# A selective scan and a gated feed-forward on eight cores: norm statistics moved from VectorE to ScalarE, and the stages placed anew

## The chip, the cores and the metric

The kernel runs on all eight NeuronCores of one Trainium2 chip. Each core takes four of the 32 sequences (rows of the batch, numbered 0 to 3 here; "rows two to four" are 1 to 3), and no core waits for another. The metric is the device time of the slowest core, in microseconds (us). A core has TensorE (PE, matrix products), VectorE (DVE), ScalarE (ACT, activations), GpSimd (POOL) and SyncE (SP, which here only issues DMAs). They run side by side and meet at semaphores.

## What is computed

One block on `x` of 32 x 512 x 256, in float32: a norm, then a Mamba layer and a feed-forward on the same normed input, both added to `x`.

```python
xn = layernorm(x)                                  # no gain
# Mamba, on a second layernorm of xn with gain and shift:
xi, z = split(ln2(xn) @ W_in)                      # 512 channels each
xc = silu(causal_conv4(xi) + conv_b)
dt_lo, B, C = split(xc @ W_xp, [16, 32])
delta = softplus(dt_lo @ W_dt + dt_bias)
h_t = h_(t-1) * exp(delta_t * A) + (delta_t * xc_t) * B_t    # 16 states a channel
y = (sum_n h_t * C_t + xc * D_skip) * silu(z)
mamba = y @ W_out + xn
ffn = (silu(xn @ wg.T) * (xn @ wu.T)) @ wd.T       # weights int32 / 127
out = x + mamba + ffn
```

## The kernel before

Per batch row there are four channel tiles (128 channels on the partitions) of eight state pairs: 32 steps a row, 128 in all. A step computes two of the 16 states for all 512 positions:

- ScalarE makes the two decays, exp(delta A) (`decays`, line 840). They go into a ring of four `decay` tiles, or, for a step whose drive is made by GpSimd, into the one PSUM tile `decay_p`, for which it first waits until the GpSimd-driven step before has been scanned.
- The drive, delta x B, is made by VectorE into PSUM (`drives`, line 989) or by GpSimd into the `h` tile itself (`pool_drive`, line 1095). `POOL_PAIRS` lists the steps that GpSimd drives, per row and tile.
- VectorE scans (line 1009), GpSimd multiplies by C (`weigh`, line 1082), and TensorE sums the states by transposing into `yT` (line 642).

Around the steps stand the *stages* of the current row's end and the next row's preparation: STATS, VAR, RSTD, NORM (mean, variance, reciprocal deviation, on VectorE, ScalarE, GpSimd and ScalarE), XN and XN2 (the two normed inputs), LN and LN2 (their transposes), SUM, XI and the convolution, Z, XSILU, XP, DT (delta by softplus), DU and DUP (delta x and its copy to PSUM), DIRECT, GATE, FFNSILU, UP, DOWN, YGATE, TURN and OUT. Before the first step of row 0, the SPREAD stages multiply rows of B and C across the partitions by TensorE (line 617), and ScalarE copies them out (line 775); behind the last copy VectorE clears the edge of `decay_p` (line 994).

What sets the order of all this is a table per row (`FIRST_PLAN`, `SECOND_PLAN`, `THIRD_PLAN`, `LAST_PLAN`): for each stage a step number per engine, relative to the row's own first step. An engine's stream is written out in that order, and each engine runs its own stream in order. Nothing is planned at run time. PSUM banks (two `general`, and `drive` as spares before the first step) are handed to the stages in TensorE's order by `banks_of`.

In row 0 VectorE does the norm's work. In rows 1 to 3 STATS is four `bn_stats` and four `bn_aggr` on VectorE (lines 873 and 879); VAR adds EPS on ScalarE (681 and 682), GpSimd raises to the power -0.5, and NORM (687 to 691) makes the shifts on ScalarE. SyncE loads the next row's `x` (line 483) behind the last B and C loads of the row before.

## Time and profile before

| | us |
|---|---|
| median of 3 runs | 515.52 (511.62 to 518.22) |
| the profiled execution | 509.18 |
| its slowest core's span (core 6) | 506.9 |
| its fastest core's span (core 2) | 499.2 |
| VectorE busy | 463.7 (91%), 364 instructions |
| TensorE busy | 446.1 (88%) |
| GpSimd busy | 423.6 (84%) |
| ScalarE busy | 362.3 (71%), 540 instructions, 45 of them table loads |

All rows below are of core 6, unless a row names another. The span begins with the loading of `x` and weights; the scans run from the 35th to the 495th us. A busy share is an average, so the waits and the single stretches say more than this table.

### The profile page before, as it was taken

Reading aid. Unit: us, or ns where it says so; the run is one execution under the profiler, and the core shown is the slowest. Engines: PE = TensorE matmul, PEld = TensorE weight load, DVE = VectorE, ACT = ScalarE, POOL = GpSimd, SP = SyncE. Lnnn points to the kernel's source line nnn. Section 1 sums busy time; section 2 is a strip of 40 time slices with the busy share of each in tenths; the row PEclk is TensorE's granted clock in tenths of the full one; section 3 lists DMA queues with packets and bytes.
Section 4 is the critical chain, followed back from the end, with each engine's and each line's share of the span. In section 5 each row is a group of like instructions: output and inputs, shape, how many; then the busy total and the mean of one; then the engine's idle time right before and its main releaser. Section 6 shows DMA issues by size and latency. Waiting matters only on the chain. (4 is left out here: it accounts for less than half of the span.)

```text
span 506.8 us, 6229 instructions; the slowest of 8 cores (499.2 to 506.9 us)
## 1 busy us (share of the span) xinstructions
PE 446.1 (88%) x2160; PEld 309.1 (61%) x2160; DVE 463.7 (91%) x364; ACT 362.3 (71%) x540; POOL 423.6 (84%) x196
## 2 busy tenths in 40 slices
PE   7789976898989887989999999999988978967795
PEld 6233755474548756576468886758545865525694
DVE  4847898999989999999999898999999999999993
ACT  3786999698987587959785568768877852868040
POOL 1003999779989999958899898998989999999990
PEclk9985898999989998888888888888899999999999
DMA  8688000000588210101289500100279502000001
GB/s 201 214 253 299 9 1 9 34 1 2 159 266 277 66 41 0 43 1 41 31 250 285 163 27 17 41 0 2 62 222 277 166 0 84 0 1 1 0 1 41
DMA packets 16862, 45.49 MB, mean 90 GB/s; under 512 B 1792, under 2 KB 11456, under 8 KB 12992
## 3 DMA queue, kind: packets, MB, share of 16 engines
q1 hardware_dynamic: 16832, 45.11, 29.7%
q8 instruction: 17, 0.28, 0.2%
q14 instruction: 13, 0.11, 0.1%
HBM read 39.86 MB, written 5.24 MB: 89 GB/s over the span
## 5 line engine op out<-in xcount | busy, mean ns | idle before, releaser
L1082 POOL TENSOR_TENSOR h<-h,BC 128x1024 f32<-128x1024 f32 x127 | 297.7, 2363 | 50.2 <-ACT BC L775 31.9
L1009 DVE TENSOR_TENSOR_SCAN h<-decay,drive 128x1024 f32<-128x1024 f32 x84 | 191.1, 2275 | 4.8 <-ACT decay L840 3.8
L642 PE MATMUL yT<-eye,h 128*128 128x128 f32 x1024 | 143.5, 292 | 21.8 <-DVE YGT L960 11.0
L642 PEld LDWEIGHTS yT<-eye,h 128*128 128x128 f32 x1024 | 126.7, 151 | 56.3 <-issue 35.4
L840 ACT ACTIVATE decay<-DELTA,negA 128x511 f32<-128x511 f32 x168 | 109.7, 709 | 0.1
L989 DVE TENSOR_TENSOR drive<-du_p,BC 128x1024 f32<-128x1024 f32 x83 | 102.1, 1230 | 6.8 <-ACT BC L775 0.2
L1009 DVE TENSOR_TENSOR_SCAN h<-decay_p,h 128x1024 f32<-128x1024 f32 x44 | 100.3, 2279 | 0.4 <-issue 0.4
L840 ACT ACTIVATE decay_p<-DELTA,negA 128x511 f32<-128x511 f32 x88 | 57.0, 680 | 23.9 <-DVE h L1009 23.7
L1095 POOL TENSOR_TENSOR h<-YGT,BC 128x1024 f32<-128x1024 f32 x24 | 56.6, 2359 | 7.2 <-PE yT L642 7.2
L670 ACT ACT_TABLE_LOAD x45 | 57.7, 1283 | 1.5 <-PEq L1165 0.7
L514 PE MATMUL general<-XNT,W_u 128*128 128x512 f32 x96 | 49.9, 655 | 5.7 <-DVE HG L933 4.4
L514 PE MATMUL general<-XNT,W_g 128*128 128x512 f32 x96 | 50.2, 656 | 3.6 <-DVE XHT L967 2.1
L1095 POOL TENSOR_TENSOR h<-XC,BC 128x1024 f32<-128x1024 f32 x20 | 47.2, 2361 | 1.3 <-PE yT L642 1.3
L521 PE MATMUL general<-W_d,HG 128*128 128x256 f32 x192 | 46.5, 395 | 1.0 <-ACT YGT L663 0.7
L521 PEld LDWEIGHTS general<-W_d,HG 128*128 128x128 f32 x192 | 36.9, 198 | 7.9 <-issue 2.2
L552 PE MATMUL general<-W_in,XHT 128*128 128x128 f32 x240 | 33.3, 301 | 5.4 <-DVE CPRE L917 3.3
L552 PEld LDWEIGHTS general<-W_in,XHT 128*128 128x128 f32 x240 | 31.8, 214 | 9.1 <-issue 9.1
L514 PEld LDWEIGHTS general<-XNT,W_u 128*128 128x128 f32 x96 | 18.4, 208 | 25.7 <-issue 16.8
L917 DVE SCALAR_TENSOR_TENSOR CPRE<-general,vecs,CPRE 128x511 f32<-128x511 f32 (+2 forms) x42 | 30.8, 744 | 3.1 <-ACT CPRE L727 2.0
L514 PEld LDWEIGHTS general<-XNT,W_g 128*128 128x128 f32 x96 | 18.2, 206 | 24.3 <-issue 16.0
L521 PE MATMUL general<-W_out,YGT 128*128 128x256 f32 x128 | 31.7, 394 | 0.7 <-ACT YGT L663 0.7
L541 PE MATMUL general<-XHT,W_in 128*128 128x512 f32 x56 | 28.5, 649 | 1.9 <-DVE CPRE L917 1.0
(95 smaller groups left out, 409.6 us busy)
## 6 DMA issues: line engine op xcount, KB each, us to landing
BC<-rows_out SPq DMA_DIRECT2D x30, 1024.0 KB, 6.7
XHT<-out SPq DMA_DIRECT2D x4, 512.0 KB, 3.5
out<-XHT SPq DMA_DIRECT2D x8, 256.0 KB, 2.3
CPRE<-x SPq DMA_DIRECT2D x3, 512.0 KB, 9.4
out<-CPRE SPq DMA_DIRECT2D x3, 512.0 KB, 3.2
W_in<-w_in SPq DMA_DIRECT2D x2, 512.0 KB, 8.3
rows_out<-xp_rows SPq DMA_DIRECT2D x8, 128.0 KB, 3.6
HG<-w_gate SPq DMA_DIRECT2D x1, 768.0 KB, 7.1
```

What stands on the lines that cost most here:

```text
L514: last = pe.matmul(bank[0:w.shape[-1], :], w, moving(c), start=(c == 0), stop=(c == tiles - 1))
L521: last = pe.matmul(bank[:, t * D:(t + 1) * D], moving(c)[:, (2 * half + t) * P:(2 * half + t + 1) * P], weight(c), start=(start and c == t ...
L541: last = pe.matmul(bank[:, :], W_in[:, c, i * P:(i + 1) * P], XHT[:, c, :], start=(c == 0), stop=(c == KD - 1))
L552: last = pe.matmul(bank[:, t * P:(t + 1) * P], XHT[:, c, t * P:(t + 1) * P], W_in[:, c, DI + i * P:DI + (i + 1) * P], start=(c == 0), stop ...
L642: last = pe.matmul(yT[:, t * P:(t + 1) * P], h[:, (STEPS * b + s) % H_RING, j, t * P:(t + 1) * P], eye[:, :], is_transpose=True, start=(pa ...
L670: act.preload_act_table_set(needed)
L840: last = nc.scalar.activation(place[:, j, 1:L], DELTA[:, tile, 1:L], ACT.Exp, scale=negA[:, tile, n:n + 1])
L917: nc.vector.scalar_tensor_tensor(out=CPRE[:, i, j:L], in0=bank[:, 0:L - j], scalar=taps[:, i, K - 1 - j:K - j], in1=CPRE[:, i, j:L], op0=A ...
L989: nc.vector.tensor_tensor(drive[:, :, :], du_from.to_broadcast([P, 2, L]), b_from, ALU.mult).then_inc(drive_made, 1)
L1009: nc.vector.tensor_tensor_scan(h[:, g % H_RING, :, :].rearrange("p a b -> p (a b)"), decayed.rearrange("p a b -> p (a b)"), driven.rearran ...
L1082: nc.gpsimd.tensor_tensor(hs, hs, BC[:, n, 2:4, :], ALU.mult).then_inc(weighted, 1)
L1095: nc.gpsimd.tensor_tensor(h[:, g % H_RING, :, :], du(tile).to_broadcast([P, 2, L]), BC[:, n, 0:2, :], ALU.mult).then_inc(pool_drive_made, 1)
```

## The change

STATS of rows 1 to 3 moves to ScalarE. A first pass of four activations (`Copy`, scale -1/D) leaves minus the mean in its accumulator output, a second one (`Square` with that as its bias) the sum of squared deviations. Both write their elementwise result into `XN`, which is free then and is overwritten by the stage XN. VAR and NORM read these sums, and the negation of `rstd` falls away. GpSimd drives 42 steps in place of 44 (10 in place of 11 in row 1, 12 in place of 13 in row 2). Nearly all step numbers in the four plans are new; two lines of one plan are shown. A few table loads are added (49 in place of 45), as stages of different table sets are no longer next to each other.

```diff
 SECOND_PLAN = {
-    ("STATS", 0): (None, None, -26.5, None), ("RSTD", 0): (None, None, None, -26.8),
-    ("NORM", 0): (None, -20.7, None, None), ("XN", 0): (None, -20.4, None, None),
+    ("STATS", 0): (None, -24.7, None, None), ("RSTD", 0): (None, None, None, -26.4),
+    ("NORM", 0): (None, -22.8, None, None), ("XN", 0): (None, -21.9, None, None),
...
 POOL_PAIRS = [
-    [(7,), (3, 7), (0, 2, 5), (0, 3, 6)],
-    [(0, 3, 6), (1, 4, 7), (1, 5), (2, 4, 6)],
-    [(0, 5, 7), (1, 3, 7), (0, 1, 3, 7), (0, 4, 6)],
-    [(1, 3, 6), (3, 6), (1, 3, 4, 6), (2, 4)],
+    [(5,), (3, 6), (0, 2, 6), (1, 3, 6)],
+    [(1, 4, 7), (2, 7), (1, 5), (2, 4, 7)],
+    [(2, 5), (0, 4, 7), (0, 1, 3, 7), (3, 4, 5)],
+    [(1, 3, 6), (3, 6), (2, 3, 4, 6), (2, 5)],
 ]
...
+                elif name == "STATS":
+
+                    act.wait_ge(x_in, 16 * row)
+                    if row >= 2:
+                        act.wait_ge(z_made, row - 1)
+                    else:
+                        wait_filled(act, "LN", KD - 1, 0)
+                    act.wait_ge(xn_made, TT * row)
+                    for t in range(TT):
+                        last = nc.scalar.activation(XN[:, t, :], X(row)[:, t, :], ACT.Copy, scale=-1.0 / D,
+                                                    accum_out=neg_mean[:, t:t + 1])
+                    last.then_inc(sums_made, 1)
+                    act.wait_ge(sums_made, 2 * row - 1)
+                    for t in range(TT):
+                        last = nc.scalar.activation(XN[:, t, :], X(row)[:, t, :], ACT.Square, bias=neg_mean[:, t:t + 1],
+                                                    accum_out=squares[:, t:t + 1])
+                    last.then_inc(sums_made, 1)
                 elif name == "VAR":
 
-                    act.wait_ge(moments_made, row + 1)
...
+                    act.wait_ge(sums_made, 2 * row)
...
                     act.wait_ge(rstd_made, 2 * row + 2)
-                    nc.scalar.activation(neg_rstd[:, :, :], rstd[:, :, :], ACT.Copy, scale=-1.0).then_inc(neg_rstd_made, 1)
                     nc.scalar.activation(sum_scale[:, :], rstd[:, 0, :], ACT.Identity, bias=norm_bias[:, 2:3])
-                    act.wait_ge(neg_rstd_made, row)
                     for t in range(TT):
-                        last = nc.scalar.activation(shifts[:, :, t], neg_rstd[:, :, t], ACT.Copy, scale=moments[:, t, 0:1])
+                        last = nc.scalar.activation(shifts[:, :, t], rstd[:, :, t], ACT.Copy, scale=neg_mean[:, t:t + 1])
...
                 if name == "STATS":
                     for t in range(TT):
-                        if row:
-                            dve.wait_ge(x_in, 16 * row)
-                        else:
-                            dve.wait_ge(first_x_in[t], 16)
+                        dve.wait_ge(first_x_in[t], 16)
                         last = nc.vector.bn_stats(stats[:, t, :], X(row)[:, t, :])
```

ScalarE's stream in row 0, from the decays of step 7 (`decay_p`) over those of steps 8 and 9 to the old VAR, before (each step's decays are two activations):

```order
L840 ACTIVATE decay_p<-DELTA,negA 128x511 x2
L670 ACT_TABLE_LOAD
L783 ACTIVATE DELTA<-general,vecs 128x512
L663 ACTIVATE HG<-general 128x512
L796 ACTIVATE du_p<-XC 128x512
L670 ACT_TABLE_LOAD
L840 ACTIVATE decay<-DELTA,negA 128x511 x4
L681 ACTIVATE norm_in<-moments,norm_bias 128x4
L682 ACTIVATE norm_in<-moments,norm_bias 128x4
L806 ACTIVATE direct<-XC,vecs 128x512
```

The same place now:

```order
L668 ACT_TABLE_LOAD
L797 ACTIVATE DELTA<-general,vecs 128x512
L661 ACTIVATE HG<-general 128x512
L668 ACT_TABLE_LOAD
L854 ACTIVATE decay<-DELTA,negA 128x511 x2
L685 ACTIVATE XN,neg_mean<-CPRE 128x256 x4
L690 ACTIVATE XN,squares<-CPRE,neg_mean 128x256 x4
L696 ACTIVATE norm_in<-squares,norm_bias 128x4
L698 ACTIVATE norm_in<-squares,norm_bias 128x4
L854 ACTIVATE decay<-DELTA,negA 128x511 x4
```

The eight accumulating activations and VAR stand behind the decays of step 7 and ahead of those of steps 8 and 9; the du_p copy and `direct` have moved further down.

VectorE's stream at the same place, before:

```order
L989 TENSOR_TENSOR drive<-du_p,BC 128x1024
L873 BN_STATS stats<-CPRE 128x6 x4
L879 BN_AGGR moments<-stats 128x2 x4
L1009 SCALAR_TENSOR_TENSOR h<-decay,drive 128x1024
L989 TENSOR_TENSOR drive<-du_p,BC 128x1024
L1009 SCALAR_TENSOR_TENSOR h<-decay_p,h 128x1024
```

VectorE now, from the drive of step 6 on (the order names the scan SCALAR_TENSOR_TENSOR):

```order
L997 TENSOR_TENSOR drive<-du_p,BC 128x1024
L1017 SCALAR_TENSOR_TENSOR h<-decay_p,h 128x1024
L1017 SCALAR_TENSOR_TENSOR h<-decay,drive 128x1024
L997 TENSOR_TENSOR drive<-du_p,BC 128x1024
L1017 SCALAR_TENSOR_TENSOR h<-decay,drive 128x1024
```

The statistics are gone, and the GpSimd-driven step (the scan of `decay_p`) is step 5 in place of step 7. The number of VectorE's drives in row 0 is unchanged.

TensorE's stream before and into the first steps, before:

```order
L514 MATMUL general<-xp_rows,W_t 128x512
L617 MATMUL decay_p<-xp_rows,eye 128x512 x6
L642 MATMUL yT<-eye,h 128x128 x8
L514 MATMUL general<-xp_rows,W_t 128x512
L514 MATMUL general<-XNT,W_g 128x512 x2
```

And now:

```order
L512 MATMUL general<-xp_rows,W_t 128x512
L615 MATMUL decay_p<-xp_rows,eye 128x512 x4
L550 MATMUL general<-W_in,XHT 128x128 x8
L615 MATMUL decay_p<-xp_rows,eye 128x512 x2
L512 MATMUL general<-xp_rows,W_t 128x512
L512 MATMUL general<-XNT,W_g 128x512 x2
L640 MATMUL yT<-eye,h 128x128 x8
```

The eight products of Z(1) (from `W_in` and `XHT`) have moved between the third and the last SPREAD stage (`decay_p<-xp_rows,eye`, two products each), and DT(2) and a GATE stage ahead of the sums of step 0.

## Rows read from the trace of the kernel before

**Rows 1.** The cores: span, mean granted TensorE clock.

```profile
core 2: 499.2 us, clock 0.966
...
core 6: 506.9 us, clock 0.899
```

**Rows 2.** VectorE's waits, 55 to 495 us: waited for, us in total, times, longest.

```profile
DVE YGT L960 <- PE yT L642: 2.5, 2, 1.7
...
DVE h L1009 <- ACT decay L840: 1.2, 1, 1.2
...
DVE CPRE L917 <- ACT CPRE L727: 0.3, 1, 0.3
```

**Rows 3.** Stretches: PE, PEld, DVE, ACT, POOL busy us (instructions), clock, DMA share, GB/s.

```profile
60.00:80.00 20.00, 13.87 (x92) 10.46 (x90) 19.02 (x20) 19.34 (x37) 19.87 (x11) 0.98 0.00 1
260.00:280.00 20.00, 20.00 (x99) 15.35 (x99) 18.70 (x12) 12.10 (x18) 20.00 (x10) 0.81 0.89 271
```

**Rows 4.** Timeline of VectorE: start, us, engine, line, operation, [idle before].

```profile
60.62 1.23 DVE L989 TENSOR_TENSOR drive<-du_p,BC 128x1024 f32<-128x1024 f32 x1
...
63.49 2.25 DVE L1009 TENSOR_TENSOR_SCAN h<-decay,drive 128x1024 f32<-128x1024 f32 x1
65.85 1.23 DVE L989 TENSOR_TENSOR drive<-du_p,BC 128x1024 f32<-128x1024 f32 x1
...
71.55 1.23 DVE L989 TENSOR_TENSOR drive<-du_p,BC 128x1024 f32<-128x1024 f32 x1
72.82 2.29 DVE L1009 TENSOR_TENSOR_SCAN h<-decay,drive 128x1024 f32<-128x1024 f32 x1
75.21 1.23 DVE L989 TENSOR_TENSOR drive<-du_p,BC 128x1024 f32<-128x1024 f32 x1
```

**Rows 5.** Groups by line: busy us, mean ns | idle before.

```profile
L670 ACT ACT_TABLE_LOAD x45 | 57.7, 1283 | 1.5 <-PEq L1165 0.7
...
L704 ACT ACTIVATE XN<-CPRE,shifts,rstd 128x256 f32<-128x256 f32 x24 | 12.4, 591 | 0.0
...
L873 DVE BATCH_NORM_STATS2 stats<-CPRE 128x6 f32<-128x256 f32 x12 | 4.2, 410 | 0.0
```

**Rows 6.** Timeline of ScalarE at VAR and DUP, rows 1 and 2.

```profile
175.04 0.30 ACT L681 ACTIVATE norm_in<-moments,norm_bias 128x4 f32<-128x4 f32 x1 [1.76 <-DVE moments L879]
...
179.00 0.60 ACT L796 ACTIVATE du_p<-XC 128x512 f32<-128x512 f32 x1 [3.46 <-DVE drive L989]
...
293.05 0.30 ACT L681 ACTIVATE norm_in<-moments,norm_bias 128x4 f32<-128x4 f32 x1 [4.07 <-DVE moments L879]
```

**Rows 7.** Timeline, ScalarE and VectorE, step 4 to step 15 of row 0.

```profile
53.10 3.78 ACT L840 ACTIVATE decay<-DELTA,negA 128x511 f32<-128x511 f32 x6
...
61.58 0.60 ACT L663 ACTIVATE HG<-general 128x512 f32<-128x512 f32 x1 [0.55 <-PE general L514]
...
83.05 1.28 ACT L670 ACT_TABLE_LOAD   x1
...
84.34 1.33 ACT L840 ACTIVATE decay<-DELTA,negA 128x511 f32<-128x511 f32 x2
...
86.77 2.29 DVE L1009 TENSOR_TENSOR_SCAN h<-decay,drive 128x1024 f32<-128x1024 f32 x1
...
90.60 0.60 ACT L663 ACTIVATE HG<-general 128x512 f32<-128x512 f32 x1 [0.92 <-PE general L514]
...
91.10 1.29 ACT L840 ACTIVATE decay_p<-DELTA,negA 128x511 f32<-128x511 f32 x2
...
92.64 2.26 DVE L1009 TENSOR_TENSOR_SCAN h<-decay_p,h 128x1024 f32<-128x1024 f32 x1
```

**Rows 8.** Timeline, end of the prologue: SPREAD, edge, Z products.

```profile
43.41 3.75 PE L617 MATMUL decay_p<-xp_rows,eye 64*128 64x512 f32 x4 [1.21 <-ACT BC L775]
...
48.30 0.06 DVE L994 MEMSET decay_p<- 128x2 f32 x1 [1.42 <-ACT BC L775]
...
54.56 2.27 PE L552 MATMUL general<-W_in,XHT 128*128 128x128 f32 x16
```

More of the change, by code:

```diff
@@ L138 @@
+    ("OUT", 2): (39.6, None, 41.1, None), ("OUT", 3): (39.8, None, 41.1, None), ("DUP", 0): (None, -0.6, None, None),
+    ("DUP", 1): (None, 8.8, None, None), ("DUP", 2): (None, 16.5, None, None), ("DUP", 3): (None, 23.2, None, None),
+    ("VAR", 0): (None, -23.55, None, None),
 }
 LAST_PLAN = {
[L141 to L143 removed]
@@ L167 @@
[L167 to L171 removed]
+    ("STATS", 0): (None, -26.35, None, None), ("RSTD", 0): (None, None, None, -28.25),
@@ L172 @@
+    ("OUT", 0): (27.8, None, None, None), ("OUT", 1): (33.7, None, None, None), ("OUT", 2): (65.7, None, 36.6, None),
+    ("OUT", 3): (72.7, None, 38.8, None), ("DUP", 0): (None, 0.8, None, None), ("DUP", 1): (None, 10.7, None, None),
+    ("DUP", 2): (None, 16.2, None, None), ("DUP", 3): (None, 25.3, None, None),
+    ("VAR", 0): (None, -26.35, None, None),
 }
```

167 lines of the change are left out of this document (78 added, 89 removed), and 91 rows, old and new, of tables (FIRST_PLAN, LAST_PLAN, SECOND_PLAN, THIRD_PLAN).

## The prediction, made before the changed kernel was run

> **What bounds the kernel now.** I read the spans of the cores first. The slowest core (6) spans 506.9 us at a mean granted clock of 0.899, core 2 only 499.2 us at 0.966 [rows 1]: the same program, 7.7 us apart. The profiled execution took 509.18 us, 2.3 us more than its slowest span; the three plain runs have a median of 515.52 us. I make the sum against 509.18 and carry its difference to the median.
>
> Then the waits of VectorE, between the 55th and the 495th us, where the 128 scans run nearly without a break. Six rows, 6.2 us in 440: the longest is 2.5 us (in two times) for TensorE ahead of the gate product, the last 0.3 us, and decays cost it 1.2 us once [rows 2]. So VectorE bounds the kernel, and an instruction taken from it there is worth its full pitch. There are two exceptions. Where the clock is granted at 0.81 of full speed, TensorE is busy 20.00 of 20 us while VectorE drops to 18.70 (second row of [rows 3]); there a shorter VectorE stream buys nothing on that core. And between 60 and 80 us ScalarE is busy 19.34 of 20 us [rows 3], as busy as VectorE: I come back to this, as it is where the change puts its first new block. GpSimd is 19.87 and 20.00 us busy in the two stretches, but none of VectorE's six waits is for it.
>
> **The change part by part.**
>
> *Statistics leave VectorE.* The trace shows the block of batch row 1: drive at 60.62, scan at 63.49, so 2.87 us, against 1.27 us from the drive at 71.55 to the scan at 72.82 [rows 4]. The block costs 1.60 us. (The 12 statistics alone are 4.2 us busy [rows 5]; the aggregates come behind them.) Three blocks: **-4.8 us**.
>
> *Two fewer steps driven by GpSimd* (44 to 42, one less in batch rows 1 and 2 each). The scan stays on VectorE, and a drive is added. From the drive at 65.85 to the one at 71.55 is one GpSimd-driven and one own step: 5.70 us. From 71.55 to 75.21 is one own step: 3.66 us [rows 4]. Two own steps are 7.32, so a converted step costs 1.62 us; where other VectorE work fills the gaps between drive and scan only the drive itself, some 1.2 us (3.66 less a scan of 2.3 and the gaps). Two steps: 2.4 to 3.2 us, I take **+3.0 us**, since most stand alone between own steps. GpSimd loses two drives, which I price at nothing: VectorE does not wait for it.
>
> *ScalarE takes the statistics.* Eight activations per batch row over 256 columns. The nearest row is the normalization over the same tile: 591 ns one by one, but 24 of them are busy for 12.4 us, 0.52 us each, since neighbours overlap [rows 5]. An accumulating pass could cost less (an activation over four columns takes 0.30 us [rows 6], and bounds it from below) or more (the sum has to be written: 0.6 us). A block is 2.4 to 4.8 us, I take 4.0 with the wait between the two passes. The Trainium skill (ScalarE: Activation LUTs, "What ACT_TABLE_LOAD costs") gives 186 ns plus 0.833 ns per element, 93 ns more for each pointer operand, and 93 ns overlap of neighbours; as an estimate of that page the block is 2.8 us. It agrees with the trace on the normalization (two pointer operands: 585 ns, against the 591 above).
>
> The four added table loads are 1.28 us each [rows 5], 5.1 us over the kernel; one stands late in batch row 0, two in row 1, one in row 2. None is in the stretch where ScalarE is full (below), and I price them at nothing; uncovered they cost 1.28 us apiece. The next decay starts 1.29 us after the load at 83.05 [rows 7], so a load costs its own length and no more. The same section of the Trainium skill puts a switch at 2.66 us with its drain; by it the four would be 10.6 us. The trace does not bear this out.
>
> *Where that work falls.* While batch row 0 runs and row 1 is prepared, ScalarE is the second bound. The decays of step 4 start at 53.10, those of step 13 at 84.34, ready at 85.67, and VectorE scans step 13 at 86.77: 1.1 us of lead. The decays of step 15 are ready at 92.39, its scan starts at 92.64: 0.25 us of lead [rows 7]. Between these ScalarE idles 0.55 us at 61.58 and 0.92 us at 90.60, both for TensorE, and nowhere else. The order of the new kernel puts between the decays of steps 4 and 15: the block (+4.0 us), a second du_p copy (+0.5), and one Z copy, one GATE copy and the negation fewer (-1.1); the sums, both normalizations and XHT are ahead of step 15 as before. That is +3.4 us. Against that stand the 1.5 us of idle time, of which perhaps 0.9 us is used, and an earlier start: in the new order DELTA(1) and its table load stand ahead of the last SPREAD copy, where ScalarE waited for TensorE, instead of behind it. That brings the step-4 decays forward by up to 1.7 us. So the decays of step 15 come at 93.3 to 95.9 us, and the scan 0.8 to 3.3 us later than now, where VectorE alone would have brought it 1.6 us sooner. I take 1.2 us later: the first block's gain is gone and **+2.8 us** stands against it. Behind step 15 come six conv products for which VectorE's own order is the bound again, so this is paid once.
>
> In the other two preparations ScalarE has room. In the old kernel it stood still at VAR, waiting for VectorE's moments: 1.76 us at 175.04 and 4.07 us at 293.05, and then 3.46 us more for a drive at 179.00 [rows 6]. The new block replaces these very waits, so I cost it at nothing; cover gone, it would be 4.0 us per block less the decays' lead.
>
> *The prologue.* The last SPREAD product (i=3) now has Z(1) in front of it. VectorE clears the edge of decay_p only when its copy is made (48.30, waited 1.42 us), and Z products take some 1.1 us per stage (16 records in 2.27 us) while the gap they fall into, between two SPREAD products, is 1.21 us [rows 8]. The cost is 0 to 1.1 us; but the scan of step 4 no longer waits 1.2 us for its decays [rows 2], so the sum is taken as **0**.
>
> *The other stages placed anew.* They can at most take VectorE's remaining waits, 6.2 us on this core. I give them **-1.0 us**. The x loads keep their order on SyncE.
>
> Sum: -4.8 + 3.0 + 2.8 + 0 - 1.0 = 0.0 us. The profiled execution stays at 509.2 us, and the median at 515.5 us. My forecast is no change, within 3 us either way.
>
> **The rivals.**
>
> *The gain arrives (faster, but under 2%).* The passes cost 0.3 us each, a block 2.4 us, and the step-4 decays come 1.7 us sooner, so ScalarE keeps ahead in the first preparation: -4.8 + 2.4, no loss there, and half of VectorE's waits gone (-3): -5.4 us, 510.1 us. For it: ScalarE is only 71% busy over the span. Against it: 0.25 us of lead at step 15.
>
> *ScalarE becomes the bound of the preparations (slower).* If a pass costs 0.6 us or more, or if the block waits for the x load with all later decays queued behind it, then the first preparation costs 3.3 + 1.6 us and the two others lose some 1.6 us each, their whole gain: -4.8 + 3.0 + 4.9 + 3.2 - 1.0 = +5.3 us, 520.8 us. It decides once a block exceeds what ScalarE waits there today, 4.07 us in the later rows. To reach 2% (10.3 us) it would take 1.7 us more at each of the three.
>
> *TensorE hides it.* If the plain runs spend long stretches at 0.81, the terms of VectorE vanish with both signs: 515.5 us, which is also my forecast's number. For it: the median is 6.3 us above the profiled time.
>
> **How the numbers follow.** Forecast (within 3 us, TensorE's case included) 0.50; faster by 3 to 10 us 0.25; slower by 3 to 10 us 0.20; beyond 10 us 0.02 faster, 0.03 slower. 2% is 10.3 us, about what a measurement of this kernel can tell from no change; so faster 0.02, same 0.95, slower 0.03. The range of 8 in 10 runs from the gaining case to the losing one: 510 to 521 us.
>
> **What would show it.** VectorE: no statistics after those of row 0, 86 drives, busy time some 3 us less (463.7 to about 461). ScalarE: 49 table loads, about 375 us busy. The scans of steps 13 to 15 of row 0 should show waits for decays, 1 to 3 us in all; if it shows none, the gaining case holds. The accumulating passes should take 0.4 to 0.6 us. No wait for the x load and no decay wait near steps 7 to 13 of rows 1 and 2; if they are there, the losing case holds. I would be wrong altogether if VectorE were to wait long for TensorE or GpSimd somewhere new, as the banks of PSUM are handed out in another order.

## The result, and the profile after

| | before | changed |
|---|---|---|
| median of 20 runs each | 515.43 us (510.36 to 519.44) | 517.42 us (515.00 to 522.33) |
| ratio | | 1.0129, 95% interval [1.0096, 1.0161] |
| the profiled execution | 509.18 us | 515.06 us |

The changed kernel is slower by 1.3%: 6.6 us (4.9 to 8.3) of 515.4. In some executions the cores of one die show a lower granted clock and the time is longer; the medians hold them and the ratios leave them out, so the two medians stand only 2.0 us apart. The forecast was no change within 3 us. The time lies in the recorded range, but the kernel moved, and it moved for reasons that stand at zero or below in the sum.

The page's busy times and, of core 6, two windows (columns: window, its length, busy time of each engine, granted TensorE clock, DMA share, GB/s); they answer to [rows 3]:

```profile
PE 467.0 (91%) x2160; PEld 324.9 (63%) x2160; DVE 462.9 (90%) x342; ACT 378.1 (74%) x589; POOL 419.6 (82%) x194
```

```profile
60.00:80.00 20.00, 12.89 (x96) 10.36 (x93) 16.68 (x10) 19.88 (x48) 19.59 (x10) 0.98 0.00 1
260.00:280.00 20.00, 20.00 (x88) 13.67 (x87) 19.05 (x14) 17.28 (x23) 18.13 (x9) 0.81 1.00 269
```

Between 60 and 80 us ScalarE is at 19.88 of 20 us and VectorE has fallen from 19.02 to 16.68, so it is idle 3.3 us for 1.0: 1.78 us of that is one wait for ScalarE and 1.06 us one for GpSimd. What VectorE waits for from 55 to 495 us, answering to [rows 2]:

```profile
DVE drive L997 <- ACT du_p L810: 2.9, 4, 1.8
DVE HG L941 <- PE general L512: 1.9, 3, 1.1
DVE YGT L968 <- PE yT L640: 1.5, 2, 1.0
DVE XHT L975 <- PE general L519: 1.1, 2, 0.8
DVE h L1017 <- POOL h L1103: 1.1, 1, 1.1
```

The first and the last are new: the copy of delta x into `du_p`, and a drive of GpSimd. The statistics block and the `du_p` wait behind it, on ScalarE and VectorE of core 6 (columns: start, length, engine, line, operation; in brackets the idle time before it and its releaser), answering to [rows 7]:

```profile
63.23 0.40 ACT L685 ACTIVATE XN<-CPRE 128x256 f32<-128x256 f32 x1
63.54 0.18 ACT L685 ACTIVATION_READ_ACCUMULATOR XN<-CPRE 128x1 f32 x1
63.63 0.40 ACT L685 ACTIVATE XN<-CPRE 128x256 f32<-128x256 f32 x1
...
66.45 0.50 ACT L690 ACTIVATE XN<-CPRE,neg_mean 128x256 f32<-128x256 f32 x1
66.85 0.19 ACT L690 ACTIVATION_READ_ACCUMULATOR XN<-CPRE,neg_mean 128x1 f32 x1
67.07 0.30 ACT L696 ACTIVATE norm_in<-squares,norm_bias 128x4 f32<-128x4 f32 x1
...
67.46 2.54 ACT L854 ACTIVATE decay<-DELTA,negA 128x511 f32<-128x511 f32 x4
69.91 0.57 ACT L661 ACTIVATE HG<-general 128x512 f32<-128x512 f32 x1
70.38 0.58 ACT L810 ACTIVATE du_p<-XC 128x512 f32<-128x512 f32 x1
```

```profile
71.00 1.23 DVE L997 TENSOR_TENSOR drive<-du_p,BC 128x1024 f32<-128x1024 f32 x1 [1.78 <-ACT du_p L810]
```

The block takes 3.8 us (63.23 to 67.07). Steps 4 to 8 add up with it: 14.7 us before, less 1.6 for the statistics, plus the two waits (1.1 and 1.8), is 16.0, and 15.9 were measured (table below). But the largest single loss stands before any of this. TensorE on core 6 in the prologue, before and then changed:

```profile
25.13 1.07 PE L565 MATMUL general<-CPRE,W_x 128*64 128x512 f32 x2 [1.15 <-ACT CPRE L750]
26.14 0.66 PE L532 MATMUL general<-eye,XN 128*128 128x128 f32 x4
26.89 1.12 PE L514 MATMUL drive<-xp_rows,W_t 16*128 16x512 f32 x2
27.94 1.98 PE L617 MATMUL decay_p<-xp_rows,eye 64*128 64x512 f32 x4
29.85 2.05 PE L552 MATMUL drive<-W_in,XHT 128*128 128x128 f32 x16
```

```profile
19.80 0.60 PE L530 MATMUL general<-eye,XN 128*128 128x128 f32 x4
...
25.48 1.07 PE L563 MATMUL general<-CPRE,W_x 128*64 128x512 f32 x2 [1.16 <-ACT CPRE L764]
27.24 1.48 PE L512 MATMUL drive<-xp_rows,W_t 16*128 16x512 f32 x2 [0.68 <-ACT xp_rows L784]
28.64 3.78 PE L615 MATMUL decay_p<-xp_rows,eye 64*128 64x512 f32 x4
32.35 3.16 PE L550 MATMUL drive<-W_in,XHT 128*128 128x128 f32 x16
```

The four transposes of LN(0) (`general<-eye,XN`) stood between the XP products and DT(0) (`drive<-xp_rows,W_t`). In the changed order they come 6 us sooner, and TensorE idles 0.68 us there. The granted clock of 28 to 32 us goes from 1.00 to 0.50 (2.4 to 1.2 GHz) with the same products in line, before and then changed:

```profile
28.00:32.00 4.00, 4.00 (x24) 2.76 (x24) 0.69 (x1) 3.48 (x6) 0.00 (x0) 1.00 0.49 56
```

```profile
28.00:32.00 4.00, 4.00 (x5) 1.16 (x4) 0.69 (x1) 2.88 (x4) 0.00 (x0) 0.50 0.54 66
```

The SPREAD pair takes 3.78 us for 1.98 and Z(0) 3.16 for 2.05. VectorE's first drive waits for the copy of that Z, before and then changed:

```profile
32.74 1.23 DVE L989 TENSOR_TENSOR drive<-XC,decay_p 128x1024 f32<-128x1024 f32 x1 [2.56 <-ACT Z L663]
```

```profile
36.34 1.23 DVE L997 TENSOR_TENSOR drive<-XC,decay_p 128x1024 f32<-128x1024 f32 x1 [5.82 <-ACT Z L661]
```

To see where the rest went I took from each core's timeline the starts of scans 0, 4, 8, 32, 64, 96 and 127. The table gives, in us, the start of the first scan (median over eight cores), the stretches between (mean over the cores), and VectorE's busy time from first to last scan, overlaps counted once. Each line is one profiled execution, so a few tenths mean nothing, and the lines come from several chips. In the line of before, cores 6 and 7 ran rows 1 and 2 at a mean clock of 0.85 to 0.88 (0.81 in places) and took 116.8 and 116.7 us there; the other six took 115.4 to 115.9 and 113.0 to 113.5. The other lines belong to experiments below.

| kernel | first scan | 0-4 | 4-8 | 8-32 | 32-64 | 64-96 | 96-127 | VectorE busy |
|---|---|---|---|---|---|---|---|---|
| before | 34.7 | 18.7 | 14.7 | 90.0 | 115.8 | 114.1 | 101.9 | 439.8 |
| changed | 37.3 | 18.2 | 15.9 | 89.8 | 116.1 | 114.8 | 103.1 | 438.8 |
| a_stats_vec | 38.1 | 18.4 | 15.9 | 90.1 | 117.9 | 116.3 | 103.1 | 443.5 |
| b_pool42 | 35.1 | 18.7 | 14.7 | 91.0 | 117.3 | 114.9 | 102.0 | 442.5 |
| b_stats_act | 34.7 | 18.3 | 15.2 | 94.0 | 114.8 | 114.9 | 102.2 | 435.7 |
| e_row1 | 34.7 | 18.4 | 14.9 | 93.6 | 115.4 | 113.2 | 101.9 | 438.0 |
| e_rows23 | 33.6 | 18.5 | 14.7 | 89.3 | 114.5 | 113.0 | 101.9 | 436.7 |
| e_fix | 36.2 | 18.5 | 15.9 | 90.2 | 116.1 | 113.7 | 103.7 | 440.0 |
| e_warm | 34.8 | 14.8 | 14.7 | 89.9 | 115.4 | 113.4 | 101.9 | 439.5 |

Changed against before: +2.7 at the start, +1.2 in steps 4 to 8, +1.2 in row 3, where no statistics are made at all, +1.0 in rows 1 and 2, and -0.7 elsewhere; 5.4 us, and the medians of the spans are 5.2 us apart (503.9 and 509.1).

### The profile page after: what moved, and what is told of

Its sections match the earlier page's. It is cut to its first block, busy times and chain, and to the rows that moved or that the text cites. A ratio compares the mean times of both kernels' runs of the same rounds, so it can differ in the third digit from the quotient of the medians.

```text
span 513.1 us, 6254 instructions; the slowest of 8 cores (505.7 to 513.1 us)
## 1 busy us (share of the span) xinstructions
PE 467.0 (91%) x2160; PEld 324.9 (63%) x2160; DVE 462.9 (90%) x342; ACT 378.1 (74%) x589; POOL 419.6 (82%) x194
## 4 chain that ended last, share of the span: by engine, by line
PE 49%; DVE 28%; ACT 15%; issue 6%; DMA 1%; DVEq 0%; SPq 0%; POOL 0%; ACTq 0%; POOLq 0%
DVE h L1017 17%; PE general L512 14%; PE general L519 13%; PE yT L640 12%; DVE drive L997 6%; DVE CPRE L925 4%; ACT decay L854 3%; ACT L668 3%; PE general L550 2%; PE general L539 2%; PE decay_p L615 2%; ACT decay_p L854 1%; PE general L563 1%; ACT HG L661 1%; DMA h<-x 1%
## 5 line engine op out<-in xcount | busy, mean ns | idle before, releaser
L1017 DVE TENSOR_TENSOR_SCAN h<-decay,drive 128x1024 f32<-128x1024 f32 x86 | 195.8, 2277 | 2.8 <-ACT decay L854 1.3
L640 PEld LDWEIGHTS yT<-eye,h 128*128 128x128 f32 x1024 | 132.0, 154 | 46.3 <-issue 34.8
L640 PE MATMUL yT<-eye,h 128*128 128x128 f32 x1024 | 147.8, 299 | 12.3 <-DVE YGT L968 8.2
L1017 DVE TENSOR_TENSOR_SCAN h<-decay_p,h 128x1024 f32<-128x1024 f32 x42 | 95.7, 2279 | 2.0 <-POOL h L1103 1.1
L512 PE MATMUL general<-XNT,W_u 128*128 128x512 f32 x96 | 53.7, 700 | 3.5 <-DVE HG L941 3.5
L512 PE MATMUL general<-XNT,W_g 128*128 128x512 f32 x96 | 53.1, 690 | 0.1
L519 PE MATMUL general<-W_d,HG 128*128 128x256 f32 x192 | 52.9, 434 | 0.0
L519 PEld LDWEIGHTS general<-W_d,HG 128*128 128x128 f32 x192 | 41.0, 220 | 8.2 <-issue 1.9
L1103 POOL TENSOR_TENSOR h<-XC,BC 128x1024 f32<-128x1024 f32 x18 | 42.6, 2368 | 0.0
L661 ACT ACTIVATE HG<-general 128x512 f32<-128x512 f32 x24 | 14.2, 590 | 24.5 <-PE general L512 23.4
```

The costliest lines, as they stand in the source:

```text
L512: last = pe.matmul(bank[0:w.shape[-1], :], w, moving(c), start=(c == 0), stop=(c == tiles - 1))
L519: last = pe.matmul(bank[:, t * D:(t + 1) * D], moving(c)[:, (2 * half + t) * P:(2 * half + t + 1) * P], weight(c), start=(start and c == t ...
L640: last = pe.matmul(yT[:, t * P:(t + 1) * P], h[:, (STEPS * b + s) % H_RING, j, t * P:(t + 1) * P], eye[:, :], is_transpose=True, start=(pa ...
L1017: nc.vector.tensor_tensor_scan(h[:, g % H_RING, :, :].rearrange("p a b -> p (a b)"), decayed.rearrange("p a b -> p (a b)"), driven.rearran ...
L1103: nc.gpsimd.tensor_tensor(h[:, g % H_RING, :, :], du(tile).to_broadcast([P, 2, L]), BC[:, n, 0:2, :], ALU.mult).then_inc(pool_drive_made, 1)
```

## The experiments

Runs sent together ran on one chip with the kernel before, and ratios are what can be compared across chips: before took 515.4, 514.5, 506.8, 506.9 and 517.6 us on the five (runs a_, b_ with c_fix, d_, e_, f_).

**The changed kernel again** (a_ref, no edit).

> The changed kernel once more, as the mark for the three others on the same chip. It should take 1.010 to 1.016 of the time before. Theory P (prologue): 2.7 us (median over the cores) of its loss is there at the first scan, since TensorE's granted clock is 0.50 from the 28th to the 32nd us and the SPREAD and Z products take twice as long. Theory S (statistics): the loss comes from the 3.8 us blocks on ScalarE. Theory D (drives): it comes from the two drives that VectorE has more.

517.73 us, 1.0088 [1.0051, 1.0126]. The result repeats, at 4.5 us, a little less than the 1.010 expected at least.

**The prologue.** Three kernels test one theory, that TensorE's clock makes the later start.

```diff
a_ln_late, on the changed kernel:
+FIRST_PLAN["LN", 0] = (-32, -4.9, None, None)
b_ln_early, on the kernel before:
+FIRST_PLAN["LN", 0] = (-40.4, -5.95, None, None)
d_warm, on the changed kernel (fillers: zeros by zeros, 128x128, into yT):
+FIRST_PLAN["WARM", 1] = (-36.95, None, None, None)
+FIRST_PLAN["WARM", 2] = (-33, None, None, None)
+FIRST_PLAN["WARM", 3] = (-31.3, None, None, None)
-                    for t in range(WARM):
+                    for t in range((WARM, 4, 4, 2)[i]):
```

> The changed kernel with one step number of row 0 undone: the transposes of LN(0) stand behind the XP products again, not ahead of them. P: TensorE does not stand still between XP and DT(0), the clock stays at full speed until about the 34th us, the first scan comes near 34.7 us on the median core in place of 37.3, and the whole is 2 to 3 us faster than a_ref (ratio to before about 1.008). S and D: the order of one TensorE stage changes nothing, 1.013 as a_ref.

515.50 us, 1.0069 [1.0015, 1.0122]; first scan at 35.3 (a_ref, same chip: 37.6). The clock of 28 to 32 us is back at 1.00 on five cores and at 0.65 to 0.78 on the three others. The two ratios, 1.0069 and 1.0088, are too close for their intervals to tell them apart.

> The kernel before with one entry added: the first plan's ('LN', 0) at (-40.4, -5.95) in place of (-34.7, -5.95), which puts the four transposes of LN(0) ahead of the XP products on TensorE, where the changed kernel has them, and leaves everything else. Theory A (the order of these two stages makes the later start): TensorE stands idle between XP and DT(0) with nothing to fill the stretch, the granted clock of 28 to 32 us falls from 1.00 towards 0.5 to 0.6, the SPREAD(0) pair and Z(0) take 3.8 and 3.2 us in place of 2.0 and 2.05, and the first scan starts at a median over the cores of 37.0 to 37.8 us in place of 34.67; the time rises by the same 2.3 to 3.0, to 517.7 to 518.4. Theory B (the later start of the changed kernel comes from its other placements of the prologue, and what the changed kernel with LN moved back showed was luck of the clock): first scan at 34.5 to 35.5, 515.4.

First scan at 37.4 (34.7 in the line of before, 34.7 and 35.1 in b_stats_act and b_pool42 on the same chip), and on core 2 TensorE does what it does in the changed kernel:

```profile
25.17 1.90 PE L515 MATMUL drive<-xp_rows,W_t 16*128 16x512 f32 x2 [0.68 <-ACT xp_rows L771]
27.00 3.78 PE L618 MATMUL decay_p<-xp_rows,eye 64*128 64x512 f32 x4
```

515.63 us, 1.0027 [0.9983, 1.0071]. So one number in the table moves the start by 2.7 us. In the time of the whole kernel it is +1.4 us, -0.9 to +3.7; theory A's 2.3 to 3.0 lies within, but so does nothing at all: the later start is shown, its price in the time of the kernel is not.

> The changed kernel with its order of the prologue kept (LN(0) ahead of XP) and filler products put into the three stretches in which TensorE stood idle there: 4, 4 and 2 products 128x128 of zeros into yT, ahead of XP(0), XP(1) and DT(0), some 1.0, 1.0 and 0.5 us. The result is the reference's, the fillers only keep TensorE at work. Theory A (the clock makes the later start): the granted clock of 28 to 32 us is 0.9 or more in place of 0.5 to 0.72, the SPREAD(0) pair takes 2.0 us in place of 3.8, and the first scan starts at a median over the cores of 35.0 to 35.8 us in place of 37.3 to 38.1; the time falls from 517.6 by some 2, to 515 to 516. Theory B (the order itself makes it, through LN(0)'s transposes and their waits): the clock may rise but the first scan stays beyond 36.8, and the time at 517 to 518.

First scan at 35.6, as A had it, and 510.79 us, 1.0084 [1.0051, 1.0116]. The clock of 28 to 32 us rose to the expected 1.00 only on cores 0 and 3 (0.57 to 0.81 on the others), but it fell later, behind most of the pair: that took 2.29 us on core 2, where the changed kernel's core 6 has 3.78, and only Z(0) still 3.35. With TensorE kept at work, most of the later start is thus gone though the order of the transposes is unchanged; 0.7 us of it is left against d_row1 and d_rows23, runs on the same chip with the old order (34.8 and 34.9).

**The statistics on ScalarE.** First the companions without the move: before's code with the changed plans and the 42 steps, STATS on VectorE.

```diff
a_stats_vec, on the kernel before:
-(its four plans and POOL_PAIRS)
+(those of the changed kernel)
+SECOND_PLAN["STATS", 0] = (None, None, -26.5, None)
+THIRD_PLAN["STATS", 0] = (None, None, -28, None)
+LAST_PLAN["STATS", 0] = (None, None, -27.5, None)
```

> The changed kernel with the statistics of rows 1 to 3 back on VectorE (all other step numbers and the GpSimd steps as changed). S: faster than a_ref by 3 us or more, ratio to before 1.007 or less. P and D: VectorE gets 3 x 1.6 us of work back and loses the one wait for du_p behind the block (1.5 to 1.8 us), so it is about 3 us slower than a_ref, 1.019. The wait of VectorE for du_p at step 8 of row 0 should be gone.

519.32 us, 1.0130 [1.0084, 1.0175]: on this chip 2.2 us slower than the changed kernel by the ratios, where 3 were expected, with intervals that overlap. Against the changed kernel VectorE is busy 4.7 us longer (443.5 and 438.8), but only rows 1 and 2 take it over in full (+1.8 and +1.5 us); row 0 is 0.3 us longer. The opposite, the move without its companions:

```diff
b_stats_act, on the changed kernel:
-(its four plans and POOL_PAIRS)
+(those of the kernel before)
+SECOND_PLAN["STATS", 0] = (None, -24.3, None, None)
+SECOND_PLAN["RSTD", 0] = (None, None, None, -25.8)
+THIRD_PLAN["STATS", 0] = (None, -24.75, None, None)
+THIRD_PLAN["ZCOPY", 0] = (None, 3.5, None, None)
+LAST_PLAN["STATS", 0] = (None, -25.5, None, None)
```

> The changed kernel's code (statistics of rows 1 to 3 as accumulating ScalarE passes) with the plans and the 44 GpSimd-driven steps of the kernel before; only what the move needs is set anew: STATS at -24.3, -24.75 and -25.5 on ScalarE, RSTD of row 1 at -25.8, ZCOPY of row 2 at 3.5. It is the move without its companions. Theory A (the move itself is worth VectorE's 4.7 us of statistics less what ScalarE's block of 3.8 us delays; the companions ate it): first scan at 34.7 as before, VectorE's busy time from first to last scan 435 (439.8 before), no du_p wait over 0.5, and 511 to 513. Theory B (the recorded rival: ScalarE becomes the bound of the preparations, the block delays decays, du_p copies or copies of XHT and XI in each row by 2 us or more): 516 to 520 with waits of VectorE for ScalarE of 5 us or more in all. Theory C (TensorE hides it: with the same work for it and waits for its products growing by what VectorE saved): 514.5 to 516.

516.56 us, 1.0061 [1.0027, 1.0095]: theory B's time, not A's. VectorE's busy time fell by 4.1 us, and the kernel is slower all the same: steps 8 to 32 took 94.0 us for 90.0. Split by rows:

```diff
e_row1, on b_stats_act: STATS of rows 2 and 3 back on VectorE (VECTOR_ROWS = (2, 3))
e_rows23, on b_stats_act: STATS of row 1 back on VectorE (VECTOR_ROWS = (1,))
```

> Plans and 44 GpSimd-driven steps of before; only row 1's statistics, made during row 0, as ScalarE passes; rows 2 and 3 on VectorE exactly as before (ScalarE turns the mean's sign in one operation of 0.2 us). It repeats the earlier run of this kind without its two VectorE operations of 128x4, which had taken 0.7 to 3.3 us each and ended when GpSimd's operation ended; they made 5.5 us of that run's 8.9. Theory A (ScalarE bounds row 0): steps 8 to 32 take 92.5 to 94 us in place of 90.0, row 1 takes as long as before or 1 more, the ratio to before is 1.005 to 1.009 (2.5 to 4.5 us). Theory B (the loss of row 0 is given back in row 1, and the rest of that run's loss was the two operations): 0.999 to 1.003.

511.23 us, 1.0104 [1.0061, 1.0148]: 5.3 us slower by moving one row's statistics, more than theory A had; in the profile steps 4 to 32 take 3.9 us longer than in e_warm, a run on the same chip without the move. On core 2 ScalarE has no gap from the block on. The table load that stands behind the `du_p` copy in the kernel before too now stands behind the block, and Z's gate (`Z<-Z`), second of the last two rows, is late for VectorE:

```profile
66.11 1.28 ACT L673 ACT_TABLE_LOAD   x1
67.41 2.56 ACT L866 ACTIVATE decay<-DELTA,negA 128x511 f32<-128x511 f32 x4
...
80.42 1.06 ACT L781 ACTIVATE Z<-Z 128x1024 f32<-128x1024 f32 x1
81.38 1.04 ACT L783 ACTIVATE Z<-Z 128x1024 f32<-128x1024 f32 x1
```

```profile
68.83 2.29 DVE L1039 TENSOR_TENSOR_SCAN h<-decay,drive 128x1024 f32<-128x1024 f32 x1 [1.32 <-issue]
...
82.52 0.69 DVE L990 TENSOR_TENSOR YGT<-yT,Z 128x512 f32<-128x512 f32 x1 [4.09 <-ACT Z L783]
```

The same gate product in the kernel before, on core 2:

```profile
76.50 0.69 DVE L960 TENSOR_TENSOR YGT<-yT,Z 128x512 f32<-128x512 f32 x1 [0.67 <-ACT Z L757]
```

The two waits, 1.32 and 4.09 us, are 4.7 us more than this one. ScalarE is later by the block of 3.8 us, VectorE earlier by the 1.6 us of its statistics, and about 0.5 us of ScalarE's idle time is used up: 4.9. The number of table loads is 45 in both kernels, so they are no part of it. In row 0 ScalarE's time counts nearly one for one.

> Plans and 44 GpSimd-driven steps of before; the statistics of rows 2 and 3 as ScalarE passes, row 1's on VectorE exactly as before; without the 128x4 operation of 0.8 us that the earlier run had. That run stood at 1.001 [0.999, 1.003]. Theory A (in rows 1 and 2 ScalarE has the time, and what VectorE saves, 3.1 us, is partly taken by products of TensorE that are late in row 2, where the earlier run had 4.9 us of idle time for 2.8): 0.997 to 0.999, 0.5 to 1.5 us faster. Theory B (TensorE sets the pace of rows 1 and 2): 1.000 to 1.002. Theory C (the whole 3.1 us arrive): 0.994.

505.22 us, 0.9960 [0.9943, 0.9977]: 2.0 us faster, between theory A (0.997 to 0.999) and C (0.994). Against the line of before, rows 1 and 2 got 1.3 and 1.1 us shorter, but that line has its two cores at the low clock. Against e_row1 and e_warm, on the same chip and with the same statistics in these rows as before, it is 0.9 us in row 1 and 0.2 to 0.4 in row 2, of 1.6 each. The rest of the 2.0 us is not found in the stretches that the edit touches; the first scan of this execution came 1.1 us sooner, for no reason in the edit. Two forerunners of this pair (d_row1 and d_rows23) turned VectorE's results into ScalarE's form by two VectorE operations on 128x4 elements.

> The complement: plans and 44 GpSimd-driven steps of before; only the statistics of row 1 (made during row 0) as ScalarE passes, at -24.3, those of rows 2 and 3 on VectorE. Theory A (ScalarE bounds row 0): steps 4 to 32 of row 0 take 4 to 5 us longer (104.7 before, 109.2 with all three rows moved), with VectorE waiting for Z's gate or for decays by 3 to 6 us there, and the time rises by 3 to 4.5, to 518 to 519.5. Theory B (the waits of row 0 are taken back later, because TensorE has its row's work to do anyway): the waits are there, row 1 is shorter by as much, and the time is 514.5 to 516.

> Plans and 44 GpSimd-driven steps of the kernel before; the statistics of rows 2 and 3 as ScalarE passes, those of row 1, which are made during row 0, on VectorE as before (with two tiny VectorE operations that hand the mean and the variance over in ScalarE's form); STATS at -24.75 and -25.5, ZCOPY of row 2 at 3.5. Theory A (ScalarE is the bound of row 0 alone: there its block of 3.8 us came out as 5.9 us of waits when all three rows were moved, while row 1 got 1.0 us shorter): row 0 takes as long as before, rows 1 and 2 lose VectorE's 1.6 us each less waits of up to 1, and the time falls by 1 to 3 us, to 511.5 to 513.5. Theory B (ScalarE is the bound in every row's preparation, and the slack in rows 1 and 2 is as small): 515 to 518. Theory C (TensorE holds the rows 1 and 2 at their length): 514 to 515.

They gave 1.0171 [1.0142, 1.0200] and 1.0010 [0.9993, 1.0026]; the last section tells why both are too slow.

**The `du_p` wait.** On a_ln_late, once the copy ahead of the block, once the GpSimd-driven step of tile 0 back in its old place.

```diff
c_fix:
+FIRST_PLAN["DUP", 1] = (None, 7.2, None, None)
d_pool7:
-    [(5,), (3, 6), (0, 2, 6), (1, 3, 6)],
+    [(7,), (3, 6), (0, 2, 6), (1, 3, 6)],
```

> The changed kernel with two entries of the first plan replaced: ('LN', 0) at (-32, -4.9), which puts LN(0)'s transposes behind XP, and ('DUP', 1) at 7.2 in place of 9.1, which puts ScalarE's copy into du_p of tile 1 ahead of the statistics block of row 1 (STATS at 7.3) rather than behind it, the VAR pair, four decays and a copy of HG. Theory A (the two waits are what the placements cost): the wait of the drive of step 8 for du_p (1.5 to 2.8 us) is gone, the pitch of steps 7 to 8 falls from 5.0-6.6 to 3.7, the block itself comes 0.5 us later, and against the kernel with LN alone moved (515.5) the time falls by 1.5 to 2.8, to 512.7 to 514.0, with the first scan at 35.3. Theory B (the slack is taken by the next operand that is late, decays of steps 9 to 15 or a TensorE product): the du_p wait is gone but waits for decays or for HG of the same size appear before step 16, and the time stays at 515.0 to 516.0.

518.50 us, 1.0077 [1.0045, 1.0108], no better than a_ln_late. On core 2 the copy has to wait for VectorE's drive of step 7, the last reader of the one `du_p` tile, and holds all of ScalarE for it; the decays are late instead:

```profile
67.85 0.60 ACT L812 ACTIVATE du_p<-XC 128x512 f32<-128x512 f32 x1 [3.02 <-DVE drive L999]
```

```profile
74.01 2.29 DVE L1019 TENSOR_TENSOR_SCAN h<-decay,drive 128x1024 f32<-128x1024 f32 x1 [2.60 <-ACT decay L856]
...
86.58 0.69 DVE L970 TENSOR_TENSOR YGT<-yT,Z 128x512 f32<-128x512 f32 x1 [2.96 <-ACT Z L773]
```

> The changed kernel with LN(0) behind XP and the GpSimd-driven step of tile 0 in row 0 back from 5 to 7. Putting the copy into du_p ahead of the statistics block alone had stalled ScalarE by 3.0 us, as du_p is one buffer and VectorE's drive of step 7 read it last; with step 7 on GpSimd the last reader on VectorE is step 6. The copy stays at 9.1, behind the block. Theory A (the pooled step's place makes the wait): the wait for GpSimd's drive of step 5 (1.0 us) is gone, and the pooled step 7 gives cover of 1.5 to 2.2 us to the copy's lateness; steps 4 to 8 take 14.7 to 15.5 us in place of 16.2, and the time is 513.5 to 515. Theory B (ScalarE is the bound of row 0, whichever of its products is waited for): steps 4 to 8 get shorter, but steps 8 to 32 longer by as much (90.4 to 91.5 or more), and the time stays at 515 to 516.5.

513.92 us, 1.0125 [1.0092, 1.0159]; steps 4 to 8 take 18.1 us, longer and not shorter, so both theories missed. VectorE reaches the drive of step 8 sooner and waits 5.10 us on core 2 (4.7 to 6.1 on the others) for the copy, which still stands behind the block. Neither placement makes the block cheap: with the copy ahead of it decays and Z are late, with the copy behind it the copy is.

**The GpSimd-driven steps.** Two steps given back to GpSimd in the changed kernel, and two taken from it in the kernel before.

```diff
a_pool44:
-    [(1, 4, 7), (2, 7), (1, 5), (2, 4, 7)],
-    [(2, 5), (0, 4, 7), (0, 1, 3, 7), (3, 4, 5)],
+    [(1, 4, 7), (2, 4, 7), (1, 5), (2, 4, 7)],
+    [(2, 5), (0, 2, 4, 7), (0, 1, 3, 7), (3, 4, 5)],
b_pool42:
-    [(0, 3, 6), (1, 4, 7), (1, 5), (2, 4, 6)],
-    [(0, 5, 7), (1, 3, 7), (0, 1, 3, 7), (0, 4, 6)],
+    [(0, 3, 6), (1, 7), (1, 5), (2, 4, 6)],
+    [(0, 5, 7), (1, 7), (0, 1, 3, 7), (0, 4, 6)],
```

> The changed kernel with 44 steps driven by GpSimd: step 12 of row 1 and step 10 of row 2 are given to it in addition. D: 3.0 us faster than a_ref (2 x 1.5), ratio about 1.007. P and S: the same gain only if the steps cost VectorE their 1.2 to 1.6 us each in this order too; if other waits take their place, 0 to 1 us.

522.07 us, 1.0183 [1.0140, 1.0227]: slower than a_ref, where two drives off VectorE should have helped (theory D had 1.007). On core 6 VectorE waits 4.9 us for GpSimd's drives and 2.7 for decays into `decay_p`:

```profile
DVE h L1017 <- POOL h L1103: 4.9, 4, 2.0
...
DVE h L1017 <- ACT decay_p L854: 2.7, 1, 2.7
```

> The kernel before with 42 steps on GpSimd in place of 44: step 4 of tile 1 in row 1 and step 3 of tile 1 in row 2 get their drive from VectorE. Theory A (VectorE pays for each): busy time from first to last scan +2.4 to +3.7 (1.23 a drive, up to 1.85 with the gaps around it), 517.8 to 519.1. Theory B (a GpSimd drive there was waited for or the step had cover from TensorE): 515.0 to 516.2. The changed kernel with two steps given back to GpSimd got slower, by 5 us of waits for GpSimd's drives and 2.7 for its decays, so A and B are near even chances here.

515.66 us, 1.0042 [1.0001, 1.0082], VectorE's busy time +2.7 us. Theory A by its mechanism, the time (+2.2, 0.05 to 4.2) just below its 2.4.

**What is left.** The changed kernel with both parts mended (LN(0) late, row 1's statistics on VectorE at -26.5); then the same with row 3's plan and pairs of before.

> The changed kernel (its plans, its 42 steps) with the two parts mended that the runs have shown to cost: LN(0) of row 0 behind XP, and row 1's statistics back on VectorE (at -26.5, VAR on ScalarE at -24.4 from the moments, as before). Rows 2 and 3 stay on ScalarE. What is left of the change is 3.1 us less on VectorE, two more drives of its own, and the placements. Theory A (the losses are the prologue, 2.3 to 2.7, and the block in row 0, about 3): 1.000 to 1.003 against before, where the changed kernel stands at 1.009 to 1.013. Theory B (the placements of rows 1 to 3 and the two drives cost as much again): 1.005 or more, with the loss between scans 32 and 127.

513.34 us, 1.0121 [1.0099, 1.0142]: theory A missed, B has the size. Its line in the table, against e_row1 and e_warm on the same chip in the stretches that these leave as they were: the first scan is still 1.4 us late, steps 4 to 8 take 1.2 us more (there a wait of 1.04 us for GpSimd's drive of step 5), rows 1 and 2 take 0.7 and 0.4 us more, and row 3 takes 1.8 us more, with up to 1.7 us in one wait for a product on the way into XHT. With some tenths in the other steps this is about 5.8 us, and the ratio says 6.1 (5.0 to 7.2). Only half of it lies between scans 32 and 127, where theory B had it all. The changed kernel itself was not run on this chip, so what the two mended parts gave back there is not known.

> The mended changed kernel (LN(0) of row 0 behind XP, row 1's statistics on VectorE; it stood at 1.012) with the plan and the GpSimd-driven steps of row 3 as in the kernel before; it still has 42 such steps. Theory A (the placements of row 3 hold what the two mended parts left: steps 96 to 127 took 103.7 us for 101.9, with a wait of 1.6 us for a product on the way into XHT in step 106): steps 96 to 127 take 101.9 to 102.2, and the ratio is 1.006 to 1.009. Theory B (TensorE's work that did not get done in row 3's place is late elsewhere): steps 96 to 127 at 103 or more, 1.010 to 1.013.

530.93 us, 1.0209 [1.0138, 1.0280], outside both theories. Row 3's old plan does not fit behind row 2's new one: steps 96 to 127 took 111.2 us, with 4.0 us of waits for decays into `decay_p` on core 4, and steps 64 to 96 took 118.9. It settles nothing on what row 3's new placements cost.

**Faster than both.** In the kernel before TensorE runs at 0.50 to 0.52 from 36 to 44 us on every core, waiting 1.21 us ahead of the last two SPREAD pairs (one of them in [rows 8]) and 0.72 ahead of the one before. Fillers go there; then both edits that won.

```diff
e_warm, on the kernel before:
+FIRST_PLAN["WARM", 1] = (-10, None, None, None)
+FIRST_PLAN["WARM", 2] = (-6.9, None, None, None)
+FIRST_PLAN["WARM", 3] = (-1.7, None, None, None)
-                    for t in range(WARM):
+                    for t in range((WARM, 2, 4, 4)[i]):
-                        pe.matmul(yT[:, 0:P], DELTA[:, 0, 0:P], DELTA[:, 0, 0:P], start=True, stop=True)
+                        operand = eye[:, :] if i else DELTA[:, 0, 0:P]
+                        pe.matmul(yT[:, 0:P], operand, operand, start=True, stop=True)
f_best, on e_rows23: these edits
```

> The kernel before with filler products of eye by eye into yT ahead of SPREAD(1), (2) and (3): 2, 4 and 4 of 128x128, in stretches in which TensorE waited 0.7, 1.2 and 1.2 us for ScalarE's copy out of the one spread tile, at a granted clock of 0.50 to 0.52 between 36 and 44 us; its result is the reference's. Theory A (TensorE's clock holds the first steps back in the kernel before too): the SPREAD pairs of (2) and (3) take 2.0 to 2.4 us in place of 3.7, steps 0 to 4 take 15.5 to 17 us in place of 18.7, and the kernel is faster than before by 1.5 to 3 us (0.994 to 0.997). Theory B (the fillers run at the low clock themselves, 0.6 us each four longer than their stretch, and delay the spreads): first steps 0.5 to 1.5 longer, 1.001 to 1.003. Theory C (steps 0 to 4 get shorter but ScalarE, the bound of row 0, takes it back by step 16): 0.999 to 1.001.

504.67 us, 0.9941 [0.9922, 0.9960]: 3.0 us faster. Core 2 between 36 and 40 us, before and then e_warm, and a filler with the pair behind it in e_warm:

```profile
36.00:40.00 4.00, 3.27 (x4) 0.67 (x2) 3.79 (x3) 1.36 (x3) 0.00 (x0) 0.50 0.81 303
```

```profile
36.00:40.00 4.00, 3.88 (x18) 2.36 (x18) 2.55 (x3) 3.33 (x6) 0.00 (x0) 1.00 0.79 256
```

```profile
38.50 1.16 PE L628 MATMUL yT<-eye 128*128 128x128 f32 x8
39.77 1.95 PE L620 MATMUL decay_p<-xp_rows,eye 64*128 64x512 f32 x4
```

Steps 0 to 4 take 14.8 us on all eight cores, for 18.7 in the line of before and 18.4 in e_row1 on the same chip.

> The kernel before with the two edits that each made it faster: the statistics of rows 2 and 3 as ScalarE passes (alone 0.996), and the filler products ahead of SPREAD(1) to (3) (alone 0.994). Plans and 44 GpSimd-driven steps of before, row 1's statistics on VectorE. Theory A (the two gains lie in different stretches, scans 0 to 4 and scans 32 to 80, and add up): 0.989 to 0.992, 4 to 5.5 us faster. Theory B (TensorE, which has less time for the same work, takes part of it back): 0.993 to 0.995. In the profile steps 0 to 4 take 14.8 us and steps 64 to 96 113.0.

513.37 us against 517.56, 0.9892 [0.9856, 0.9928], about 5.6 us faster: by the ratios the gains add up (0.9941 x 0.9960 is 0.9901). The profile does not show how. Steps 0 to 4 take the expected 14.8 and 15.1 us on cores 4 and 7 alone and 19.9 to 21.2 on the six others, more than in the kernel before, and there the fillers run at the low clock themselves. Core 4 and then core 6:

```profile
40.00:44.00 4.00, 3.42 (x15) 1.82 (x14) 3.82 (x3) 3.98 (x7) 2.37 (x1) 1.00 0.66 262
```

```profile
40.00:44.00 4.00, 4.00 (x10) 1.96 (x8) 3.59 (x3) 1.36 (x3) 0.00 (x0) 0.50 0.79 324
```

So fillers can also cost time: the four of one stretch take 2.07 us on core 6 where they take 1.16 on core 2 of e_warm. The mean granted clock of this execution is 0.85 to 0.86 on cores 0 to 3, but 0.907 on core 6, so it is not those four alone. How often this happens is not measured.

## Why the prediction was wrong, step by step

- *Statistics leave VectorE, -4.8.* Right in size: 4.7 us of busy time.
- *ScalarE's block in row 0, +2.8.* The passes were priced right (0.40 and 0.50 us, block 3.8 for the 4.0 taken), and ScalarE is the second bound as said. Where it would show was wrong. No decay was late at steps 13 to 15; the `du_p` copy was at step 8. The sum took net +1.2 for row 0 (2.8 less the 1.6 saved); between the changed kernel and a_stats_vec row 0 from step 4 on differs by -0.3, so the block took 1.3 us for the 2.8. In before's placements the same block cost 5.3 us net (3.1 to 7.5), far more. I had also written that without waits at steps 13 to 15 the gaining case holds; the missing waits proved nothing.
- *Rows 1 and 2 hidden.* Right in the changed kernel: -1.8 and -1.5 us there against a_stats_vec. With the plans of before, less arrives: e_rows23 is faster than before, but by 0.9 and 0.2 to 0.4 us in these rows.
- *Two drives, +3.0.* Right in the kernel before: 2.7 us of busy time and 2.2 us of time in b_pool42. In the changed kernel it does not work backwards: a_pool44 gave two drives back to GpSimd and was slower, so "VectorE does not wait for it" held for the kernel before alone.
- *Prologue, 0.* **Failed.** I priced Z(1) between the SPREAD products and overlooked the other move in the same table, LN(0) ahead of XP, since four transposes of 0.66 us are nothing by their length. As the last work ahead of DT(0) they decide the start: the first scan came 2.7 us later in b_ln_early and 2.3 us sooner in a_ln_late, and with fillers in TensorE's idle stretches (d_warm) most of it came back, so it goes through TensorE's clock. In the time of the whole kernel no single one of these runs shows it clear of noise.
- *Other stages placed anew, -1.0.* **Failed**, with the wrong sign. I let them take away waits that exist [rows 2] and no new ones appear. New ones did: with the start left out, changed stands at +2.7 us against before; the statistics gave -3.6 (row 0 and rows 1 and 2, above) and the drives took 2.7, which leaves some +3.6 for the placements. That figure is a remainder, not a measurement. a_stats_vec, which has the placements without the move, shows where: steps 4 to 8 and row 3 are 1.2 us longer each, the first by the wait of 1.0 us for GpSimd's drive of step 5. No run has row 3's placements alone.
- *The switches, nothing.* Not contradicted and not tested: a_stats_vec has the four added loads too, and no run takes them out. The Trainium skill (ScalarE: Activation LUTs, "What ACT_TABLE_LOAD costs") gives 2.66 us with the drain; here, as in the kernel before, the next decay starts 1.30 us after the load (66.11 to 67.41 in e_row1).

Of the rivals, "ScalarE becomes the bound of the preparations" is true of row 0 alone, and the losses of rows 1 and 2 that it needed did not come. Shown are the later start and what the statistics and the drives do; that the other placements cost the rest follows from e_fix, which still has them and stands at +6.1 us, but which of them costs what is open beyond the wait for GpSimd in step 5. Open too is why e_fix, with two losses mended, is no nearer to before (1.0121) than the changed kernel (1.0129 and 1.0088). TensorE's clock was higher there (0.94 on the mean of the cores, 0.91 in the changed kernel's profile), so VectorE's losses may be less covered; that was not tried.

## What to carry to other kernels

Price a moved instruction by what it leaves behind as well: four transposes of 0.66 us, moved 6 us forward on TensorE, took its clock of 28 to 32 us from 1.00 to 0.50 on core 6 and made the first scan 2.3 to 2.7 us later. A few filler products in known waits made a tuned kernel 0.6% faster, but in one profile they ran at the low clock on six of eight cores and cost time there, so look at every core. Compare stretches only with a profile of the same chip and clock: here that turned a gain of 1.1 us into one of 0.2 to 0.4. Give work to an engine row by row: the same move gained in rows 1 and 2 and lost in row 0, where the 20 us window showed the receiver full. And when a wait is mended, look at the queue behind the mended instruction before you count the gain; here the copy moved forward stalled its whole engine for a buffer.
